# Four edits around a mixture-of-experts layer: z1 joined to the experts' result before W3, value weights centred by matmul, scans and a division in other places

## The chip, the cores and the metric

The kernel is one program on all 8 cores of one Trainium2 chip. The metric is device time in microseconds (us) of the slowest core. Each core has a TensorE (PE) for matmuls, a VectorE (DVE), a ScalarE (ACT), a GpSimd (POOL), and a SyncE (SP) that here only issues DMAs. The engines run their own instruction streams in order and wait for each other through semaphores.

## The reference, cut to what matters

Two layers, each with attention and a feed-forward part, on `x` of shape (4, 256, 256). Ahead of each of the four parts stands the same conditioning, a scan over the 256 tokens in both directions (`_bi_wkv`), whose result `z` is the part's input:

```python
a = a * decay + exp(k) * v          # numerator's scan, forward and in reverse
b = b * decay + exp(k)              # denominator's scan, forward and in reverse
z = sigmoid(r) * (num / max(den, 1e-8)) * (0.8 + 0.2 * tf)

x = x + attention0(z0)              # 16 heads
x = x + ffn0(z1)                    # the part that the change is about
x = x + rwkv_attention(z2)          # 32 heads of 8 channels
x = x + fp8_linear(z3)

def ffn0(z1):
    logits = z1.reshape(b, -1) @ switch_w.T + switch_b      # router: needs all of z1
    gate, top = top_k(softmax(logits), 2)
    o = sum over the 2 chosen experts of gate * (w2 @ gelu(w1 @ z1 + b1) + b2)
    return (z1 + o) @ w3.T + b3

# in rwkv_attention the heads' output y is normalised over the 8 channels of a head:
yn = (y - mean(y)) / sqrt(var(y) + eps) * gamma + beta
```

The mean over a head's channels can be taken out of the value weights ahead of time, so that `y - mean(y)` comes out of the matmuls directly. The kernel does this: `wvc` holds the centred value weights.

## The kernel before, in words

Two cores share one of the four batch entries: both compute layers 0 to 2 for all 256 tokens, and layer 3 and the last part for their own 128 tokens (`OWN`). Channels lie on the 128 partitions in two blocks (`NB`, index `k`), tokens along the free dimension. Nothing is pipelined over tiles: each engine has one hand-written sequence, and the order of the lines under `@block.tensor`, `@block.vector`, `@block.scalar` and `@block.gpsimd` is the order of the work.

`scan(l, m, back, k)` on VectorE is one scan of layer `l` for the numerator (`m` = 0) or the denominator (`m` = 1), forward (line 964) or backward (line 962), for channel block `k`. Layer 3's results lie in `fwd_odd` and `bwd_odd`.

The stretch that the change touches runs as follows. TensorE applies Wo of layer 0 (line 736). VectorE ends layer 2's scans (signal `num_scans2`), TensorE begins to add up layer 2's numerator with identity matmuls (`second_num`, line 727), and as soon as `z1` is there it does the router's matmuls (line 751). VectorE and TensorE then pass the router's small results to and fro (lines 1144 to 1186): logits, the two largest, their experts' weights (`chosen`, line 775), block-diagonal weight tiles `bd`. TensorE does the experts' first matmuls (line 790), ScalarE the Gelu (line 519), TensorE the second matmuls (line 800, signal `e_full`). `W3 @ (z1 + o)` is accumulated in two banks together with the residual `x1` (line 769): `third` (line 765) applies W3 to `z1`, line 810 applies W3 to the experts' result `zF`, of which ScalarE copies block 0 out of its bank (line 524) and VectorE block 1 (line 1202). When a bank is complete (`w3_full`), ScalarE takes its sigmoid (line 528), VectorE makes `z2` from it (line 1216), and TensorE starts the next part (line 839).

In free places VectorE also makes `wvc` (a reduction at line 1095, a combination at 1192) and `wbf`, the last layer's weights (lines 1196 and 1198). GpSimd adds up layer 3's scans (lines 383 to 388) and multiplies by the reciprocal (lines 392 and 393). The names that a row shows are those of buffers: `zF` is `rec`, `zpad` (z2) is `k_heads`, `w16` is `ratio`, `x1` and `x2` are `xc`.

Of the kernel before, what the change touches and what calls it, by code (L numbers as in the profile page):

```python
# [30 lines left out]
P = 128  # L31
# [41 lines left out]
CONSTS = {"ident": P, "mean8": P, "ones": P, "negd": P, "negi": P, "smask": P, "diagm": 32,  # L73
# [26 lines left out]
def build(nc, d):  # L100

    with ExitStack() as ctx:
        def sb(name, shape, dt=F32):
            return ctx.enter_context(nc.sbuf_tensor(name, shape, dt))
# [83 lines left out]
        wvm = sb("wvm", [P, NB * H1])  # L188
# [51 lines left out]
        def bk(i):  # L240
            return bank[i // 2][:, 512 * (i % 2):512 * (i % 2) + 512]
# [66 lines left out]
        def _(pool):  # L308
# [80 lines left out]
            pool.wait_ge(s["rec"], 3)  # L389
            pool.wait_ge(s["num_sum3"], 1)  # L390
            pool.wait_ge(s["den_max3"], 1)
            G.tensor_tensor(own_eukv[:], own_eukv[:], own_rec[:], ALU.mult)
            G.tensor_tensor(own_euk[:], own_euk[:], own_rec[:], ALU.mult).then_inc(s["rec_used"], 1)

        @block.scalar
        def _(act):
# [134 lines left out]

            act.wait_ge(s["r1_full"], 1)
# [35 lines left out]
        def _(pe):  # L568
# [171 lines left out]

            pe.wait_ge(s["num_scans2"], 1)
# [22 lines left out]
            def third(o, k):  # L764
                mm(bk(SUM_BANK[o])[:, 0:T], mat("w3")[:, k, o * P:(o + 1) * P], z1[:, k], start=False, stop=False)

# [5 lines left out]
            third(0, 0)  # L772
# [4 lines left out]
            third(0, 1)  # L777
# [4 lines left out]

            pe.wait_ge(s["bd1"], 1)
# [9 lines left out]
            third_residual(1)  # L793
# [51 lines left out]
            def rwkv_scores(kb):  # L845
                if kb == 0:
                    pe.wait_ge(s["rm"], 1)
                    pe.wait_ge(s["kown"], 1)
                    pe.wait_ge(s["experts0"], 1)
                    pe.wait_ge(s["experts1"], 1)  # L850
# [86 lines left out]
        def _(dve):  # L937
# [15 lines left out]
            def after(n):  # L953
                dve.wait_ge(s["vec_step"], n)
# [139 lines left out]
            dve.wait_ge(s["in_rwkv"], 16)  # L1094
            wvm_ready = step(V.reduce_sum(wvm[:], mat("v1").rearrange("p k (h c) -> p (k h) c", c=D1), axis=X))
# [43 lines left out]
            dve.wait_ge(s["own_padded"], 1)  # L1139
            scans(3, 1, False)  # L1140
            scan(3, 0, False, 0)
# [38 lines left out]
            for k in range(TOPK):  # L1180
# [10 lines left out]
            after(wvm_ready)  # L1191
            V.scalar_tensor_tensor(wvc[:].rearrange("p k (h c) -> p (k h) c", c=D1), inner(wvm[:], D1), -1.0 / D1,
                                   mat("v1").rearrange("p k (h c) -> p (k h) c", c=D1), ALU.mult,
                                   ALU.add).then_inc(s["wvc"], 1)
            dve.wait_ge(s["w16"], 1)
            link(V.tensor_scalar(w16[:].bitcast(U16), w16[:].bitcast(U16), 0x017F, 7, ALU.bitwise_and,
                                 ALU.logical_shift_left))
            V.tensor_scalar(wbf[:].rearrange("p k o -> p (k o)"), w16[:].bitcast(F16), 256.0, None,
                            ALU.mult).then_inc(s["wbf"], 1)
# [6 lines left out]
            scans(3, 1, True).then_inc(s["scan_done"], 1)  # L1206
            scan(3, 0, False, 1)
# [79 lines left out]
            dve.wait_ge(s["rec_used"], 3)  # L1287
            V.scalar_tensor_tensor(rat3[:], own_euk[:], 2.0, own_eukv[:], ALU.subtract,
# [36 lines left out]
def shared_arrays(h):  # L1325
# [4 lines left out]
    weights = np.stack([by_partition(m.T).reshape(P, NB * C) for m in mats], axis=1)  # L1330
# [6 lines left out]
    made = {"ident": np.eye(P), "mean8": same / D1, "ones": np.ones((P, P)),  # L1337
# [57 lines left out]
```

## Time and profile before

| | |
|---|---|
| time, median of 3 runs | 82.48 us (82.44 to 82.48) |
| the profiled execution's own time | 82.76 us |
| its span, first to last instruction, slowest core (core 1) | 81.0 us; the others 80.1 to 80.6 us |
| busy: PE, VectorE, ScalarE, GpSimd | 67.6, 67.3, 51.7, 23.9 us |
| chain that ended last, by engine | PE 46%, VectorE 30%, ScalarE 11%, DMA 5%, issue 4% |

PE and VectorE are each busy for 83% of the span and hand the work to each other; the chain that ended last goes from one to the other, with ScalarE between. A matmul of float32 data appears as two instructions. Matmuls are pipelined: a row's duration is longer than the distance to the next start.

### The profile page before, as it was taken

The numbers are of one execution on the slowest core, as the hardware profiler recorded it, in microseconds if no ns is written. First come the engines' busy times: TensorE is split into PE (matmuls) and PEld (weight loads), VectorE is DVE, ScalarE is ACT, GpSimd is POOL, SyncE is SP. The second block draws the span as 40 slices with busy tenths as digits, with TensorE's granted clock in tenths as the row PEclk, the third lists the DMA queues.
The fourth block names the chain that finished last, engine by engine and source line by source line (L and its number), as shares of the span: only waits on it lengthen the run. The fifth ranks groups of instructions, "written<-read, shape, count | busy, mean of one in ns | idle before, by whom it ended". The sixth has DMA issues, their size and how long they took to land.

```text
span 81.0 us, 1748 instructions; the slowest of 8 cores (80.1 to 81.0 us)
## 1 busy us (share of the span) xinstructions
PE 67.6 (83%) x651; PEld 44.8 (55%) x651; DVE 67.3 (83%) x170; ACT 51.7 (64%) x120; POOL 23.9 (29%) x32
## 2 busy tenths in 40 slices
PE   4994498689999779999899999999799999877120
PEld 1332275277656336455776656538497897766010
DVE  0069999999995997999699978899899898965780
ACT  0650645959999996999849974556826059569200
POOL 7200000000099999990382000000000640084000
PEclk9999999999999999999999999999999999999955
DMA  0619899999895000005999960000000000000001
GB/s 1 198 7 250 214 273 288 331 340 348 258 376 180 4 0 0 0 0 69 190 202 223 219 138 4 8 0 0 0 0 0 8 0 0 8 0 4 0 0 65
DMA packets 2458, 8.51 MB, mean 105 GB/s; under 512 B 530, under 2 KB 1298, under 8 KB 1938
## 3 DMA queue, kind: packets, MB, share of 16 engines
q1 hardware_dynamic: 1872, 6.17, 25.1%
q0 software_dynamic: 288, 2.10, 13.2%
q10 hardware_dynamic: 290, 0.14, 0.6%
q8 instruction: 5, 0.08, 0.4%
q14 instruction: 3, 0.02, 0.1%
HBM read 8.27 MB, written 0.13 MB: 104 GB/s over the span
## 4 chain that ended last, share of the span: by engine, by line
PE 46%; DVE 30%; ACT 11%; DMA 5%; issue 4%; DVEq 0%
ACT probs L463 5%; DMA small<-in_small 5%; DVE bwd_even L962 4%; PE bank L583 4%; PE bank L624 4%; PE bank L828 3%; DVE fwd_even L964 3%; DVE row_max L1064 3%; PE bank L577 3%; PE bank L858 3%; PE bank L839 3%; PE bank L657 2%; PE bank L696 2%; PE bank L751 2%; PE bank L822 2%
## 5 line engine op out<-in xcount | busy, mean ns | idle before, releaser
L413 ACT ACTIVATE wmask<-consts,numbers 128x128 f32<-128x128 f32 x32 | 9.9, 392 | 0.8 <-DVE numbers L1035 0.8
L407 ACT ACT_TABLE_LOAD x6 | 7.7, 1283 | 2.4 <-issue 2.3
L330 POOL TENSOR_TENSOR eu<-eu,fk 128x512 f32<-128x512 f32 x2 | 2.9, 1463 | 19.8 <-DVE bwd_odd L962 19.8
L577 PE MATMUL bank<-consts_bf 128*128 128x512 bf16 x24 | 6.7, 381 | 0.6 <-DVE q_heads L1071 0.4
L383 POOL TENSOR_TENSOR fwd_odd<-fwd_odd,bwd_odd 128x256 f32<-128x256 f32 x1 | 0.6, 633 | 20.3 <-PE bank L858 20.3
L964 DVE TENSOR_TENSOR_SCAN fwd_even<-numbers,seq 128x256 f32<-128x256 f32 x8 | 6.5, 823 | 0.0
L590 PE MATMUL bank<-still 128*128 128x512 bf16 x15 | 5.6, 540 | 1.1 <-POOL still L318 1.1
L463 ACT ACTIVATE probs<-bank 128x1024 f32<-128x1024 f32 x6 | 5.8, 1021 | 0.8 <-PE bank L583 0.8
L1256 DVE TENSOR_TENSOR probs<-bank,wmask 128x1024 f32<-128x1024 f32 x4 | 4.8, 1220 | 0.6 <-PE bank L858 0.6
L962 DVE TENSOR_TENSOR_SCAN bwd_even<-seq,numbers 128x255 f32<-128x255 f32 x8 | 5.1, 661 | 0.0
L962 DVE TENSOR_TENSOR_SCAN bwd_odd<-seq,numbers 128x255 f32<-128x255 f32 (+1 forms) x8 | 5.1, 669 | 0.0
L964 DVE TENSOR_TENSOR_SCAN fwd_odd<-numbers,seq 128x256 f32<-128x256 f32 (+1 forms) x8 | 5.0, 671 | 0.0
L1056 DVE TENSOR_REDUCE row_max<-bank 128x4 f32<-128x1024 f32 x4 | 4.8, 1212 | 0.0
L577 PEld LDWEIGHTS bank<-consts_bf 128*128 128x128 bf16 x24 | 2.2, 97 | 3.9 <-DVE q_heads L1071 1.5
L590 PEld LDWEIGHTS bank<-still 128*128 128x128 bf16 x15 | 1.9, 131 | 4.0 <-issue 2.7
L624 PE MATMUL bank<-z,weights 128*128 128x256 f32 x16 | 3.9, 386 | 0.2 <-DVE z L1029 0.2
L979 DVE TENSOR_SCALAR numbers<-small 128x8 f32<-128x8 f32 x1 | 0.2, 172 | 4.5 <-DMA small<-in_small 4.5
L624 PEld LDWEIGHTS bank<-z,weights 128*128 128x128 f32 x16 | 2.9, 190 | 1.1 <-DVE z L1029 0.6
L583 PE MATMUL bank<-k_heads,q_heads 32*128 32x256 f32 (+1 forms) x64 | 3.5, 341 | 0.0
L583 PE MATMUL bank<-q_heads,k_heads 32*128 32x256 f32 (+1 forms) x64 | 3.5, 341 | 0.0
L1064 DVE TENSOR_REDUCE row_max<-bank 128x8 f32<-128x1024 f32 x2 | 2.4, 1220 | 0.9 <-PE bank L583 0.9
L583 PEld LDWEIGHTS bank<-k_heads,q_heads 32*128 32x128 f32 x64 | 2.4, 185 | 1.1 <-issue 1.1
(246 smaller groups left out, 182.1 us busy)
## 6 DMA issues: line engine op xcount, KB each, us to landing
switch<-in_switch SPq DMA_DIRECT2D x1, 2048.0 KB, 15.6
wmask<-in_own POOLq DMA_DIRECT2D x2, 1024.0 KB, 12.2
weights<-in_weights SPq DMA_DIRECT2D x1, 1280.0 KB, 18.0
weights<-in_weights SPq DMA_DIRECT2D x1, 768.0 KB, 7.0
weights<-in_weights SPq DMA_DIRECT2D x1, 512.0 KB, 10.3
consts<-in_consts SPq DMA_DIRECT2D x1, 405.5 KB, 7.9
fk<-in_fside SPq DMA_DIRECT2D x1, 256.0 KB, 3.5
x<-in_x SPq DMA_DIRECT2D x1, 256.0 KB, 4.0
```

The source lines that it names most:

```text
L407: A.add_instruction(mybir.InstLoadActFuncSet(name=nc.get_next_instruction_name(), act_func_set_id=which))
L413: A.activation(wmask[:, h], const("negd"), ACT.Exp, scale=lam[:, h:h + 1]).then_inc(s["wmask"], 1)
L463: A.activation(probs[:, 2 * u + rp], pair(base + 2 * rp)[:].rearrange("p (b n) -> p b n", b=2), ACT.Exp, scale=D0 ** -0.5).then_inc(s["pro ...
L577: mm(four(base + g, n), identb, mask[kind].unsqueeze(1).to_broadcast([P, 512 // n, n]), start=True, stop=False)
L583: last = mm(four(base + g, n)[:, b], left(rows, e, c), right(rows, e, c), start=False, stop=(b == len(blocks) - 1), tile_position=(32 * g, 0))
L590: mm(bk(at), still[:, 0:P], still[:], start=True, stop=True)
L624: last = mm(bk(at)[:, 0:T], mat(name + "0")[:, k, o * P:(o + 1) * P], z0[:, k], start=(k == 0), stop=(k == NB - 1))
L962: return V.tensor_tensor_scan(b, seq[:, m, k, 1:T][:, ::-1], decay.to_broadcast([P, T - 1]), 0.0, ALU.add, ALU.mult)
L964: return V.tensor_tensor_scan(f, decay.to_broadcast([P, T]), seq[:, m, k], 0.0, ALU.mult, ALU.add)
L1056: V.reduce_max(wide_max(kb, rp), pair(base + 2 * rp)[:].rearrange("p (g e t) -> p g e t", g=2, e=2), axis=X).then_inc(s["max_done"], 1)
L1064: V.reduce_max(narrow_max(rp), pair(base + 2 * rp)[:].rearrange("p (g k e t) -> p g k e t", g=2, k=NB, e=2), axis=X).then_inc(s["max_done" ...
L1256: V.tensor_tensor(masked[:, n].rearrange("p r n -> p (r n)"), pair((4, 0)[n % 2])[:], wmask[:, h:h + 8].rearrange("p h t -> p (h t)"), ALU ...
```

## The change

1. `z1` is added to the experts' result on VectorE, in the instruction that takes it out of its bank, for both blocks (signal `ffn`), and W3 is applied once: the four `third` matmuls and ScalarE's copy of block 0 are gone, and the residual of block 1 stands where the second `third` was.
2. `wvc` comes from four float32 matmuls of 128 columns on TensorE, v1's weights against a constant `centre`, and a ScalarE copy. The reduction and the combination on VectorE are gone; the constants' DMA grows by 128 columns (64 KB).
3. Layer 3's forward denominator scan of block 0 moves ahead, to where the reduction was; a forward numerator scan moves up with it; the two backward denominator scans stand on both sides of the experts' addition.
4. `wbf`'s second step moves from VectorE to ScalarE, and GpSimd multiplies the denominator by its reciprocal as soon as that is there, ahead of the numerator's sum.

```diff
@@ gpsimd
             G.tensor_scalar(own_euk[:], own_euk[:], 1e-8, None, ALU.max).then_inc(s["den_max3"], 1)
+            pool.wait_ge(s["rec"], 3)
+            pool.wait_ge(s["den_max3"], 1)
+            G.tensor_tensor(own_euk[:], own_euk[:], own_rec[:], ALU.mult).then_inc(s["rec_used"], 1)
             pool.wait_ge(s["scan_done"], SCANS_DONE[3, 0])
...
-            G.tensor_tensor(own_eukv[:], own_eukv[:], own_rec[:], ALU.mult)
-            G.tensor_tensor(own_euk[:], own_euk[:], own_rec[:], ALU.mult).then_inc(s["rec_used"], 1)
+            G.tensor_tensor(own_eukv[:], own_eukv[:], own_rec[:], ALU.mult).then_inc(s["num3"], 1)
@@ scalar
+            act.wait_ge(s["wv_full"], 1)
+            A.activation(flat(wvc[:]), bk(4), ACT.Copy).then_inc(s["wvc"], 1)
             act.wait_ge(s["below"], 1)
...
-            act.wait_ge(s["b2s"], 1)
-            act.wait_ge(s["e_full"], 1)
-            A.activation(zF[:, 0], bk(4)[:, 0:T], ACT.Identity, bias=b2s[:]).then_inc(s["experts0"], 1)
             load(SIGMOID_SET)
...
+            act.wait_ge(s["w_bits"], 1)
+            A.activation(wbf[:].rearrange("p k o -> p (k o)"), w16[:].bitcast(F16), ACT.Copy,
+                         scale=256.0).then_inc(s["wbf"], 1)
             act.wait_ge(s["r1_full"], 1)
@@ tensor
+            pe.wait_ge(s["in_rwkv"], 16)
+            pe.wait_ge(s["in_consts"], 16)
+            for k in range(NB):
+                for o in range(NB):
+                    last = mm(bk(4)[:, k * C + o * P:k * C + (o + 1) * P], mat("v1")[:, o, k * P:(k + 1) * P],
+                              const("centre"), start=True, stop=True)
+            last.then_inc(s["wv_full"], 1)
             pe.wait_ge(s["num_scans2"], 1)
             second_num(0, 1)
...
             third_residual(0)
-            third(0, 0)
...
-            third(0, 1)
+            third_residual(1)
...
-            third_residual(1)
             pe.wait_ge(s["bd2"], 1)
...
-            third(1, 0)
-            for k in range(NB):
-                pe.wait_ge(s[f"experts{k}"], 1)
+            for k in range(NB):
+                pe.wait_ge(s["ffn"], k + 1)
                 for o in range(NB):
-                    if (k, o) == (0, 1):
-                        third(1, 1)
                     last = mm(bk(2 + o)[:, 0:T], mat("w3")[:, k, o * P:(o + 1) * P], zF[:, k],
@@ vector
             take(1)
-            dve.wait_ge(s["in_rwkv"], 16)
-            wvm_ready = step(V.reduce_sum(wvm[:], mat("v1").rearrange("p k (h c) -> p (k h) c", c=D1), axis=X))
+            dve.wait_ge(s["own_padded"], 1)
+            scan(3, 1, False, 0)
             max_into_q(1)
...
-            scans(3, 1, False)
-            scan(3, 0, False, 0)
+            scan(3, 1, False, 1)
+            scans(3, 0, False)
             dve.wait_ge(s["lg_full"], 1)
...
             num_times(1)
-            after(wvm_ready)
-            V.scalar_tensor_tensor(wvc[:]...
-            dve.wait_ge(s["w16"], 1)
...
-            dve.wait_ge(s["e_full"], 2)
-            V.tensor_scalar(zF[:, 1], bk(5)[:, 0:T], b2s[:], None, ALU.add).then_inc(s["experts1"], 1)
-            dve.wait_ge(s["num2"], NB)
-            for k in range(NB):
-                quotient(2, k)
-            scans(3, 1, True).then_inc(s["scan_done"], 1)
-            scan(3, 0, False, 1)
+            scan(3, 1, True, 0)
+            dve.wait_ge(s["b2s"], 1)
+            for k in range(NB):
+                dve.wait_ge(s["e_full"], k + 1)
+                V.scalar_tensor_tensor(zF[:, k], bk(4 + k)[:, 0:T], b2s[:], z1[:, k], ALU.add,
+                                       ALU.add).then_inc(s["ffn"], 1)
+            dve.wait_ge(s["num2"], NB)
+            for k in range(NB):
+                quotient(2, k)
+            scan(3, 1, True, 1).then_inc(s["scan_done"], 1)
+            dve.wait_ge(s["w16"], 1)
+            V.tensor_scalar(w16[:].bitcast(U16), w16[:].bitcast(U16), 0x017F, 7, ALU.bitwise_and,
+                            ALU.logical_shift_left).then_inc(s["w_bits"], 1)
             dve.wait_ge(s["ratio"], 2 * NB)
```

On TensorE, between Wo of layer 0 and the router, the program before has these rows (`zT` is the attention's output, `switch` the router's weights, the identity is in `consts`):

```order
L736 MATMUL bank<-zT,weights 128x256 x4
L727 MATMUL bank<-fwd_even,consts 128x256
L727 MATMUL bank<-eu,consts 128x256
L751 MATMUL bank<-switch,z 32x256 x16
L727 MATMUL bank<-bwd_even,consts 128x256
```

and the changed one has these:

```order
L737 MATMUL bank<-zT,weights 128x256 x4
L746 MATMUL bank<-consts,weights 128x128 x4
L728 MATMUL bank<-fwd_even,consts 128x256
L728 MATMUL bank<-eu,consts 128x256
L759 MATMUL bank<-switch,z 32x256 x16
```

Four matmuls now stand in front of the second numerator's and the router's.

On TensorE, from the router's last small matmul (the one from `hot`) to the start of the next part, before:

```order
L775 MATMUL bank<-hot,consts 128x68
L765 MATMUL bank<-z,weights 128x256
L790 MATMUL bank<-z,bd 32x256 x16
L769 MATMUL bank<-xc,consts 128x256
L800 MATMUL bank<-probs,bd 32x256 x16
L765 MATMUL bank<-z,weights 128x256
L810 MATMUL bank<-rec,weights 128x256
L765 MATMUL bank<-z,weights 128x256
L810 MATMUL bank<-rec,weights 128x256 x3
```

and in the changed program:

```order
L779 MATMUL bank<-hot,consts 128x68
L774 MATMUL bank<-xc,consts 128x256
L795 MATMUL bank<-z,bd 32x256 x16
L804 MATMUL bank<-probs,bd 32x256 x16
L811 MATMUL bank<-rec,weights 128x256 x4
```

Of six matmuls behind the experts' second ones four are left, and the residual's has taken the place of a `third`.

On VectorE, in layer 0's attention, the difference at the place of the reduction is this piece:

```order
 L1071 TENSOR_TENSOR q_heads<-q_heads,bank 128x2x256
 L1056 TENSOR_REDUCE row_max<-bank 128x2x2
-L1095 TENSOR_REDUCE wvm<-weights 128x64
+L964 ISA
+L964 SCALAR_TENSOR_TENSOR fwd_odd<-numbers,seq 128x256
 L1071 TENSOR_TENSOR q_heads<-q_heads,bank 128x2x256
 L964 SCALAR_TENSOR_TENSOR fwd_even<-numbers,seq 128x256 x2
```

A scan of layer 3 has come in where the reduction went out.

## Rows read from the trace of the kernel before

**Rows 1.** The chain that ended last, in order: start, us, what

```profile
44.56 1.13 PE bank L727 x4
...
56.86 0.48 ACT sig L528
```

**Rows 2.** Timeline of PE, Wo to router: start, us, engine, line

```profile
42.58 1.89 PE L736 MATMUL bank<-zT,weights 128*128 128x256 f32 x8
...
45.10 0.59 PE L727 MATMUL bank<-eu,consts 128*128 128x256 f32 x2
45.62 1.93 PE L751 MATMUL bank<-switch,z 128*32 128x256 f32 x32
```

**Rows 3.** Timeline of PE, matmuls of 128 columns and what follows

```profile
60.09 1.06 PE L822 MATMUL bank<-zaug,weights 128*128 128x128 f32 x8
60.98 1.03 PE L828 MATMUL bank<-wvc,zaug 128*128 128x256 f32 x4
```

**Rows 4.** Timeline of PE, experts' second matmuls to the next part

```profile
53.05 1.15 PE L800 MATMUL bank<-probs,bd 32*32 32x256 f32 x32
...
54.82 0.70 PE L810 MATMUL bank<-rec,weights 128*128 128x256 f32 x2
...
55.79 1.46 PE L810 MATMUL bank<-rec,weights 128*128 128x256 f32 x6
57.09 0.59 PE L590 MATMUL bank<-still 128*128 128x512 bf16 x2
```

**Rows 5.** Timeline of ScalarE, its copy of the experts' result

```profile
54.30 0.47 ACT L524 ACTIVATE rec<-bank,b2s 128x256 f32<-128x256 f32 x1 [0.81 <-PE bank L800]
```

**Rows 6.** Timeline of VectorE in the same layer, idle time in brackets

```profile
53.18 0.68 DVE L1192 SCALAR_TENSOR_TENSOR wvc<-wvm,weights 128x512 f32<-128x512 f32 x1
...
54.80 0.75 DVE L1111 SCALAR_TENSOR_TENSOR ratio<-eu 128x256 f32<-128x256 f32 x2
55.47 1.26 DVE L962 TENSOR_TENSOR_SCAN bwd_odd<-seq,numbers 128x255 f32 x2
...
57.47 0.88 DVE L1216 SCALAR_TENSOR_TENSOR k_heads<-sig,numbers,ratio 128x256 f32<-128x256 f32 x2 [0.16 <-ACT sig L528]
```

**Rows 7.** Timeline of VectorE around the place of the reduction

```profile
31.05 0.67 DVE L1095 TENSOR_REDUCE wvm<-weights 128x64 f32<-128x512 f32 x1
32.15 0.69 DVE L1071 TENSOR_TENSOR q_heads<-q_heads,bank 128x512 f32<-128x512 f32 x1 [0.42 <-PE bank L640]
32.75 2.42 DVE L964 TENSOR_TENSOR_SCAN fwd_even<-numbers,seq 128x256 f32<-128x256 f32 x2
...
39.00 0.86 DVE L1107 COPY zaug<-bank 128x256 f32<-128x256 f32 x2 [0.16 <-PE bank L664]
```

**Rows 8.** Timeline of GpSimd over the same time

```profile
30.50 1.27 POOL L350 TENSOR_TENSOR eu<-eu,rec 128x512 f32<-128x512 f32 x1
31.73 1.28 POOL L351 TENSOR_TENSOR eu<-eu,rec 128x512 f32<-128x512 f32 x1
```

**Rows 9.** Timelines of ScalarE and PE, exponentials and weighted sums

```profile
34.58 3.86 ACT L463 ACTIVATE probs<-bank 128x1024 f32<-128x1024 f32 x4
...
38.31 1.06 PE L664 MATMUL bank<-probs,vaug 128*32 128x128 f32 x32
```

**Rows 10.** Timelines of ScalarE and VectorE at the places of the small edits

```profile
13.88 2.44 ACT L413 ACTIVATE wmask<-consts,numbers 128x128 f32<-128x128 f32 x8 [0.81 <-DVE numbers L1035]
...
49.78 0.21 ACT L513 ACTIVATE sgp<-below 128x8 f32<-128x8 f32 x1 [1.70 <-DVE below L1158]
...
60.29 0.88 ACT L534 ACTIVATE rest<-bank,small 128x128 f32<-128x128 f32 x3 [1.79 <-PE bank L839]
...
74.35 0.42 DVE L1288 SCALAR_TENSOR_TENSOR sig<-eu 128x256 f32<-128x256 f32 x1
```

**Rows 11.** Core 0: stretch, length, then busy us of PE, PEld, DVE, ACT, POOL, PE's clock

```profile
76.00:78.00 2.00, 0.40 (x4) 0.24 (x4) 1.94 (x9) 0.00 (x0) 0.00 (x0) 1.00 0.00 0
```

**Rows 12.** Core 1, the slowest, the same stretch

```profile
76.00:78.00 2.00, 0.49 (x4) 0.35 (x4) 1.96 (x12) 0.00 (x0) 0.00 (x0) 0.71 0.00 0
```

More of the change, by code:

```diff
@@ L71 @@
 NSMALL = LESS_COL + 2
-CONSTS = {"ident": P, "mean8": P, "ones": P, "negd": P, "negi": P, "smask": P, "diagm": 32,
+CONSTS = {"ident": P, "mean8": P, "centre": P, "ones": P, "negd": P, "negi": P, "smask": P, "diagm": 32,
           "bdm": 8, "place": P, "iota": 1, "negj": 1, "eps": 1}
@@ L187, in build @@
         wvc = sb("wvc", [P, NB, C])
-        wvm = sb("wvm", [P, NB * H1])
         zpad = reuse(ke, 0, "p (k t) -> p k t", n=NB * (T + 1), k=NB)
@@ L388, in _ @@
             G.tensor_tensor(own_eukv[:], own_eukv[:], own_sum[:, 0], ALU.add).then_inc(s["num_sum3"], 1)
-            pool.wait_ge(s["rec"], 3)
             pool.wait_ge(s["num_sum3"], 1)
-            pool.wait_ge(s["den_max3"], 1)
-            G.tensor_tensor(own_eukv[:], own_eukv[:], own_rec[:], ALU.mult)
-            G.tensor_tensor(own_euk[:], own_euk[:], own_rec[:], ALU.mult).then_inc(s["rec_used"], 1)
+            G.tensor_tensor(own_eukv[:], own_eukv[:], own_rec[:], ALU.mult).then_inc(s["num3"], 1)
         @block.scalar
@@ L762, in _ @@
             second_num(1, 2).then_inc(s["num_sum2"], 1)
-            def third(o, k):
-                mm(bk(SUM_BANK[o])[:, 0:T], mat("w3")[:, k, o * P:(o + 1) * P], z1[:, k], start=False, stop=False)
             def third_residual(o):
@@ L781, in turned @@
                 return slice(32 * i, 32 * i + 32), slice(32 * n, 32 * n + 32)
+            pe.wait_ge(s["wvc"], 1)
             pe.wait_ge(s["bd1"], 1)
@@ L848, in rwkv_scores @@
                     pe.wait_ge(s["kown"], 1)
-                    pe.wait_ge(s["experts0"], 1)
-                    pe.wait_ge(s["experts1"], 1)
+                    pe.wait_ge(s["ffn"], NB)
                     pe.wait_ge(s["rdec"], NB)
@@ L1137, in _ @@
                                        ALU.mult).then_inc(s["z1"], 1)
-            dve.wait_ge(s["own_padded"], 1)
-            scans(3, 1, False)
-            scan(3, 0, False, 0)
+            scan(3, 1, False, 1)
+            scans(3, 0, False)
             dve.wait_ge(s["lg_full"], 1)
@@ L1190, in _ @@
             num_times(1)
-            after(wvm_ready)
-            V.scalar_tensor_tensor(wvc[:].rearrange("p k (h c) -> p (k h) c", c=D1), inner(wvm[:], D1), -1.0 / D1,
-                                   mat("v1").rearrange("p k (h c) -> p (k h) c", c=D1), ALU.mult,
-                                   ALU.add).then_inc(s["wvc"], 1)
-            dve.wait_ge(s["w16"], 1)
[L1196 to L1199, printed above, removed]
+            scan(3, 1, True, 0)
             dve.wait_ge(s["b2s"], 1)
-            dve.wait_ge(s["e_full"], 2)
-            V.tensor_scalar(zF[:, 1], bk(5)[:, 0:T], b2s[:], None, ALU.add).then_inc(s["experts1"], 1)
+            for k in range(NB):
+                dve.wait_ge(s["e_full"], k + 1)
+                V.scalar_tensor_tensor(zF[:, k], bk(4 + k)[:, 0:T], b2s[:], z1[:, k], ALU.add,
+                                       ALU.add).then_inc(s["ffn"], 1)
             dve.wait_ge(s["num2"], NB)
@@ L1287, in _ @@
             dve.wait_ge(s["rec_used"], 3)
+            dve.wait_ge(s["num3"], 1)
             V.scalar_tensor_tensor(rat3[:], own_euk[:], 2.0, own_eukv[:], ALU.subtract,
@@ L1329, in shared_arrays @@
             h["L1_attn_Wr"], h["L1_attn_Wk"], h["L1_attn_Wv"], h["L1_attn_Wg"], h["L1_attn_Wo"]]
-    weights = np.stack([by_partition(m.T).reshape(P, NB * C) for m in mats], axis=1)
+    weights = np.stack([by_partition(m if n == "v1" else m.T).reshape(P, NB * C) for n, m in zip(MATS, mats)], axis=1)
     swt = h["L0_ffn_switch_w"].reshape(E, 8, 32, NB, P)
@@ L1336, in shared_arrays @@
     same = t[:, None] // D1 == t[None, :] // D1
-    made = {"ident": np.eye(P), "mean8": same / D1, "ones": np.ones((P, P)),
+    made = {"ident": np.eye(P), "mean8": same / D1, "centre": np.eye(P) - same / D1, "ones": np.ones((P, P)),
             "negd": np.where(ahead > 0, 1 - ahead, NEVER), "negi": np.broadcast_to(-t, (P, P)), "smask": same,
```

## The prediction

> **What bounds the kernel now.** I read the chain that ended last first, then the timelines of PE, VectorE and ScalarE around each edit. The chain [rows 1] runs over TensorE's first numerator matmul at 44.56, which waits for the scans that VectorE has just ended, over the router and the experts, and to ScalarE's sigmoid at 56.86. Inside that stretch the engines pass small results to each other and nothing overlaps the chain, so a TensorE instruction ahead of the router's matmuls moves all that follows, and so does one between the experts and that sigmoid. The reader is to see two places: the start of the router's matmuls at 45.62 [rows 2], which gets later, and the run of W3 matmuls from 54.82 to 57.09 [rows 4], which gets shorter. The rest of the change lies beside the chain.
>
> **Cost: the centring matmuls.** Matmuls of 256 columns start 0.217 apart (six instructions from 55.79 to 57.09 [rows 4]). Wo's eight start at 42.58 [rows 2], so TensorE could start something else at 42.58 + 8 x 0.217 = 44.31; it starts at 44.56 [rows 1], because the scans end then. These 0.25 us are idle and the only cover that the new work has. Four float32 matmuls of 128 columns are eight instructions. Eight of that shape with weights of the same size take 60.98 - 60.09 = 0.89 from their first start to the next group's [rows 3]. The first numerator matmul then starts at 44.31 + 0.89 = 45.20. Its scans are long done by then, so it does not pay the slower start after idle time: before, its two instructions took 45.10 - 44.56 = 0.54, now 0.43. The second numerator's start 45.63, and the router's 0.52 later, as before (45.62 - 45.10 [rows 2]): 46.15. Against 45.62 the router is **0.53 later**. Bounds: 0.89 - 0.25 = 0.64 if the slower start is paid anyway; for the price itself, 0.89 is from the same shape, and at worst the eight cost as much as 256 columns each, 1.73, which makes 1.37.
>
> Layer 0's scores and sums are ahead of this, and z1 is made while the centring matmuls run.
>
> **Gain: W3 once.** Of the four `third` matmuls only those on the chain count. The first stood in a wait for `hot`. The second's place is taken by the residual of block 1, of the same shape, so the experts' first matmuls start as before. The residual's old place, between the experts' two groups, becomes free, but the second half of the second group waits for the second Gelu anyway: I take 0, at most 0.1. Behind the experts ScalarE's copy started at 54.30 and took 0.47 [rows 5], and W3 on it started at 54.82 [rows 4]. Now VectorE does it. It is free: where `wvc`'s combination started at 53.18 [rows 6] stands one scan of 0.6 (two took 1.26 [rows 6]), so to 53.8. An operation of this kind and size takes 0.48 (two in 0.88, 0.40 apart [rows 6]), so block 0 is done at 54.75 to 54.78 and W3 starts at about 54.79, 0.03 sooner; block 1 is done 0.4 later, when TensorE is still at block 0. Between that start and the sigmoid there were four pairs of instructions, one of them a `third`: 54.82, 0.54 for the first after idle time, the `third`, then 55.79 and 56.22, whose end releases ScalarE at 56.86. Now there are three. One pair is 0.43. Together **0.46 sooner**, with 0.43 to 0.50 as bounds, 0.6 with the Gelu's 0.1.
>
> z2 follows its sigmoid by 57.47 - 56.86 = 0.61 with VectorE free [rows 1, 6]. Is it free now? Block 1's addition starts at 54.67, two quotients cost 55.47 - 54.80 = 0.67 [rows 6], so the second backward scan starts at 55.74, ends its turn at 56.34, and the bit operation on `w16` adds 0.3: 56.65. z2 is due at 56.40 + 0.61 = 57.01. The cover is about 0.3 us; without it each tenth counts in full.
>
> **Edits that I cost at nothing.** ScalarE's copy of `wvc` stands ahead of an activation that waited 1.70 us [rows 10]. `wbf` on ScalarE stands ahead of one that waited 1.79 us [rows 10]; either is one operation of 512 elements, under 0.7 us, and neither slack is reduced by the shifts above by more than 0.5. GpSimd's earlier multiplication saves 0.7 us ahead of VectorE's quotient at 74.35, which shows no wait for it [rows 10]. The constants' DMA brings 64 KB more: the first reader, ScalarE's masks, was released by VectorE at 13.88 and not by the DMA [rows 10]; a later start of some tenths would still be caught by the idle time behind it.
>
> **The moved scan.** This is the edit that could hurt. Where the reduction took 0.67 at 31.05 there is now a scan, and VectorE then waited 0.42 us for TensorE [rows 7]. A scan costs 0.6 when GpSimd is idle. But the two scans from 32.75 took 2.42 together [rows 7], 1.16 more than the pair at 55.47, and GpSimd was working then; it also works at 31.05, on operations of 1.27 and 1.28 us that follow one another without a gap [rows 8]. I take it that the scan stands until the operation that it meets is over, 30.50 + 1.27 = 31.77, and then takes 0.55: done at 32.32, the next VectorE operation starts at about 32.25 instead of 32.15, 0.10 late. Bounds: nothing (done at 31.7 like the reduction), and 1.82 (2.42 less one free scan), which makes it 0.65 late. Behind it are scores, then ScalarE's exponentials, which end at 38.44, while TensorE needs the last of them half-way through its 32 matmuls that start at 38.31, at about 38.7 [rows 9]. So about 0.2 us is covered. GpSimd's next operation is held back in turn, and with it the pair of scans at 32.75, by 0.4 by the same reckoning; they lead to VectorE's copies at 39.00, which had 0.16 to wait [rows 7] and whose readers on TensorE first do four transposes for ScalarE's half. I take 0 for both.
>
> The Trainium skill's page "SBUF — State Buffer", section "Who interferes with whom", says that a VectorE instruction with two SBUF inputs and a GpSimd instruction that reads SBUF exclude each other, for the whole instruction. By that rule the scan waits for GpSimd where the reduction, with one input, did not; the 2.42 us agree with it. By the rule the price of the scan is 1.2 to 1.3 us and the sum stays as it is; by the row of a free scan it is 0.6 and the sum is also the same, since 0.1 is covered.
>
> **Sum.** 0.53 - 0.46 = +0.07 us. On the profiled execution (82.76 us with a span of 81.0) that gives 82.83; the runs' median lies 0.28 lower, at 82.48, and the forecast for it is **82.55**. A measurement of this kernel tells about 0.2%, 0.165 us, from no change.
>
> **Rivals.**
> - *The scan's wait comes through (slower).* VectorE's operation at 32.15 is up to 0.65 late, 0.2 of it covered: +0.45, 83.0. It decides from a lateness of about 0.3. For it: GpSimd's two operations leave no gap, and a scan could lose twice. Against it: the pair that met two operations lost 1.16 in all. If the copies at 39.00 are hit as well, 83.1. Chance 0.17.
> - *The centring costs more, or the W3 run gives less (slower).* If the slower start is paid and GpSimd or a semaphore costs VectorE 0.1 at 54.27, the net is +0.2, 82.7. With 256-column prices it is 83.4. Chance 0.11.
> - *More comes back (faster).* The residual's place between the experts' groups gives its 0.1, and the last four matmuls run at the full clock on the slowest core. In the stretch that holds them the granted clock was 1.00 on core 0 and 0.71 on core 1 [rows 11, 12]: for part of it core 1 was down from 2.4 to 1.2 GHz, after TensorE had waited for VectorE's rounding steps. Such a shift is worth some 0.1 to 0.2 on that core, and a tenth's change in when work ends could bring it or take it. Time 82.3. For it: the cores differ in it already. Against it: nothing near the end changes. Chance 0.16.
> - *Forecast*: the two terms nearly cancel, 82.35 to 82.65. Chance 0.56.
>
> **How the numbers follow.** Within 0.2% is 82.32 to 82.65, the forecast's own range: 0.56. Slower are the first two rivals, 0.28; faster the third, 0.16. The range reaches from 82.25 to 82.95, which leaves out the last of the slower cases.
>
> **What would show it.** Right: the centring matmuls directly behind Wo's, the router's first matmul about 0.5 later against Wo's start, ScalarE's sigmoid 0.4 to 0.5 sooner against the experts' second group, a scan of about 1.2 us at 31, and the exponentials and copies at their old times. Wrong: the first exponential after the masks later than 34.6, idle time of TensorE ahead of the transposes at 39.7, VectorE without idle time before z2, or a clock below 1 between 48 and 58, where TensorE has more gaps than before.

## The result: 0.24 us faster, from a place that the prediction had passed over

The changed kernel takes 82.32 us (median of 13 runs), the kernel before 82.50 us in runs on the same chip (13 runs). The ratio is 0.9971 (95% interval 0.9963 to 0.9978), 0.24 us less (0.18 to 0.30). It is worked out from the fast runs alone, without the one slow run of the 13 (83.67 us, two cores of one die longer at a lower clock), so it is not the quotient of the two medians, which lie 0.18 apart. The prediction said 82.55 us, +0.07; the sign was wrong.

In the profile of after the slowest core is core 4, with a span of 80.5 us (before: 81.0 on core 1). The chain of work that ended last, from Wo to the next part (start, us, what):

```profile
43.00 1.29 PE bank L737 x6
44.29 0.89 PE bank L746 x8
45.18 0.87 PE bank L728 x4
...
53.40 1.26 PE bank L804 x32
54.66 0.49 DVE rec L1194
...
55.20 1.58 PE bank L811 x6
56.80 0.48 ACT sig L526
...
57.42 0.50 DVE k_heads L1211
```

The centring matmuls stand in it with 0.89 us, and between the experts and W3 it goes over VectorE's addition. Before, the chain stayed on TensorE there, over one of the `third` matmuls:

```profile
54.20 0.63 PE bank L765 x2
54.83 0.69 PE bank L810 x2
```

ScalarE's copy ended beside it, at 54.77 [rows 5]. TensorE's timeline of the same stretches (start, us, engine, line, idle time in brackets):

```profile
42.40 1.89 PE L737 MATMUL bank<-zT,weights 128*128 128x256 f32 x8
44.13 1.05 PE L746 MATMUL bank<-consts,weights 128*128 128x128 f32 x8
45.02 0.60 PE L728 MATMUL bank<-fwd_even,consts 128*128 128x256 f32 x2
...
45.98 1.93 PE L759 MATMUL bank<-switch,z 128*32 128x256 f32 x32
...
53.40 1.15 PE L804 MATMUL bank<-probs,bd 32*32 32x256 f32 x32 [0.57 <-ACT probs L520]
55.20 1.99 PE L811 MATMUL bank<-rec,weights 128*128 128x256 f32 x8 [0.64 <-DVE rec L1194]
```

From Wo's start to the router's are 3.58 us (before 45.62 - 42.58 = 3.04 [rows 2]). From the experts' second matmuls to W3 are 1.80 us (before 54.82 - 53.05 = 1.77 [rows 4]), and from W3 to the sigmoid 1.60 (before 56.86 - 54.82 = 2.04 [rows 1, 4]).

The early part, VectorE and then GpSimd [rows 7, 8]:

```profile
30.87 1.27 DVE L964 TENSOR_TENSOR_SCAN fwd_odd<-numbers,seq 128x256 f32 x1
32.06 0.66 DVE L1071 TENSOR_TENSOR q_heads<-q_heads,bank 128x512 f32<-128x512 f32 x1
32.64 2.73 DVE L964 TENSOR_TENSOR_SCAN fwd_even<-numbers,seq 128x256 f32<-128x256 f32 x2
```

```profile
30.33 1.26 POOL L349 TENSOR_TENSOR eu<-eu,rec 128x512 f32<-128x512 f32 x1
31.55 1.66 POOL L350 TENSOR_TENSOR eu<-eu,rec 128x512 f32<-128x512 f32 x1
```

The scan takes 1.27 us, and GpSimd's operation behind it 1.66 in place of 1.28.

Up to here the change costs 0.12 us. The rest lies near the end, where the prediction had looked at nothing but one quotient. VectorE before, core 1:

```profile
72.23 0.34 DVE L1278 SCALAR_TENSOR_TENSOR eu<-bank,numbers,eu 128x128 f32<-128x128 f32 x1
73.62 0.29 DVE L1281 TENSOR_TENSOR eu<-eu 128x128 f32<-128x128 f32 x1 [1.05 <-ACT eu L559]
```

and after, core 4:

```profile
72.17 0.34 DVE L1273 SCALAR_TENSOR_TENSOR eu<-bank,numbers,eu 128x128 f32<-128x128 f32 x1
73.18 0.29 DVE L1276 TENSOR_TENSOR eu<-eu 128x128 f32<-128x128 f32 x1 [0.67 <-ACT eu L560]
```

The second row of each is `yr[1]`, the second product with `rstd` (in the part of the kernel that normalises the heads' output; `rstd` is the reciprocal root, from ScalarE, line 559 before and 560 after). The timeline puts the whole idle time down to ScalarE. The chain takes it apart (a row with DVEq is VectorE's sequencer, here with a wait of its own). Before:

```profile
72.83 0.32 ACT eu L559
73.15 0.03 issue
73.17 0.02 DVEq L1280
73.19 0.42 issue
73.62 0.29 DVE eu L1281
...
75.01 0.29 ACT sig L565
```

and after:

```profile
72.77 0.32 ACT eu L560
...
73.44 1.28 ACT L406
...
74.73 0.29 ACT sig L566
```

Before, VectorE's wait (L1280) was satisfied at 73.17 and the product started only at 73.62: 0.42 us of "issue", waiting for nothing that the profile shows. After, that is gone, and what ends last ahead of the last sigmoid is ScalarE's own table load.

The cores start at different times, so the two executions are compared by the distance between rows, the median over the eight cores. These repeat to about 0.01 us:

| stretch, us | before | after | change |
|---|---|---|---|
| VectorE's first operation to Wo | 38.11 | 38.11 | 0 |
| Wo to the router | 3.04 | 3.58 | +0.535 |
| router to the experts' second matmuls | 7.42 | 7.42 | 0 |
| these to layer 2's sigmoid | 3.81 | 3.40 | -0.41 |
| sigmoid to `r1` (TensorE's first matmul of it) | 1.35 | 1.35 | 0 |
| `r1` to the end of `rstd[1]` on ScalarE | 14.93 | 14.93 | 0 |
| end of `rstd[1]` to `yr[1]` | 0.48 | 0.10 | -0.38 |
| `yr[1]` to the last sigmoid | 1.40 | 1.55 | +0.15 |
| last sigmoid to the last four matmuls | 2.49 | 2.49 | 0 |

The changes add up to -0.10. The last four matmuls and the output behind them take 1.11 us on some cores and up to 1.30 on others, in both kernels.

### The profile page after: what moved, and what is told of

Its sections match the earlier page's. It is cut to its first block, busy times and chain, and to the rows that moved or that the text cites. A ratio compares the mean times of both kernels' runs of the same rounds, so it can differ in the third digit from the quotient of the medians.

```text
span 80.5 us, 1749 instructions; the slowest of 8 cores (80.1 to 80.5 us)
## 1 busy us (share of the span) xinstructions
PE 66.4 (83%) x651; PEld 44.4 (55%) x651; DVE 66.9 (83%) x168; ACT 52.1 (65%) x121; POOL 24.3 (30%) x32
## 4 chain that ended last, share of the span: by engine, by line
PE 49%; DVE 26%; ACT 14%; DMA 4%; issue 3%; DVEq 0%; ACTq 0%
ACT probs L462 5%; DMA small<-in_small 4%; PE bank L584 4%; PE bank L625 4%; PE bank L829 3%; DVE fwd_even L964 3%; DVE bwd_even L962 3%; DVE row_max L1064 3%; PE bank L578 3%; PE bank L858 3%; PE bank L840 3%; PE bank L658 2%; PE bank L697 2%; PE bank L759 2%; PE bank L823 2%
## 5 line engine op out<-in xcount | busy, mean ns | idle before, releaser
L964 DVE TENSOR_TENSOR_SCAN fwd_odd<-numbers,seq 128x256 f32<-128x256 f32 (+1 forms) x8 | 5.7, 749 | 0.0
```

The source lines that it names most:

```text
L964: return V.tensor_tensor_scan(f, decay.to_broadcast([P, T]), seq[:, m, k], 0.0, ALU.mult, ALU.add)
```

## The experiments

All ratios are against the kernel before, in runs on the same chip, with 95% intervals. "The gap" is the time from the end of `rstd[1]` to `yr[1]`, 0.48 us before and 0.10 after. Two theories at first: A, GpSimd's late multiplication, which stood at 72.35 to 73.08 on core 0 where the product started at 72.99, holds VectorE, and the change moves it away; B, the gap comes from elsewhere.

**GpSimd's multiplication early, in the kernel before.** Part 4 of the change alone:

```diff
+            G.tensor_tensor(own_euk[:], own_euk[:], own_rec[:], ALU.mult).then_inc(s["rec_used"], 1)
             pool.wait_ge(s["scan_done"], SCANS_DONE[3, 0])
...
-            G.tensor_tensor(own_euk[:], own_euk[:], own_rec[:], ALU.mult).then_inc(s["rec_used"], 1)
```

> The kernel before with one edit: GpSimd multiplies layer 3's denominator by its reciprocal as soon as that is there, ahead of the numerator's sum. Theory A (VectorE's first operation of the last normalisation, with two inputs in SBUF, stood until GpSimd's last multiplication was over): the gap between ScalarE's last reciprocal root and that operation falls from 0.48 to 0.10 us, the last sigmoid gains some 0.15 less because ScalarE's table load then ends last, and the time falls by 0.22 us (ratio 0.9973). Theory B (the gain comes from W3 once or from the scans' places, the multiplication is off the chain as I had costed it): ratio 1.000, gap still 0.48.

**The multiplication late, in the changed kernel.** The same lines the other way round.

> The changed kernel with that one edit undone: both multiplications at the end again. Theory A: gap 0.48 again, and what is left of the change costs 0.53 - 0.41 = 0.12 us against the kernel before: ratio 1.0015. Theory B: still faster than before, ratio 0.997.

**A GpSimd instruction that only writes, or one that also reads, behind the changed kernel's last multiplication:**

```diff
             G.tensor_tensor(own_eukv[:], own_eukv[:], own_rec[:], ALU.mult).then_inc(s["num3"], 1)
+            G.memset(scratch[:, 2:6], 0.0)
```

and in the other kernel `G.tensor_tensor(scratch[:, 1], scratch[:, 0], scratch[:, 0], ALU.mult)` in the memset's place.

> The changed kernel with a GpSimd operation added behind the last multiplication, a memset of 1024 columns (about 0.95 us) that reads nothing. Theory A in the form that only GpSimd operations that read SBUF hold VectorE's two-input operation back: gap 0.10, same time as the changed kernel. If any GpSimd work holds it back: gap 0.7 to 0.8, 0.4 us or more slower than the changed kernel.

> The changed kernel with a GpSimd multiplication of 256 columns (0.73 us) added behind the last one, on tiles that nothing else uses, so that no data is shared. Theory A (a port, not a datum): the gap is 0.4 to 0.5 again and 0.2 us of the gain goes, a time equal to the mult-late kernel. If the wait in the kernel before was one for data or a semaphore of the late multiplication: gap 0.10, same time as the changed kernel.

| kernel | median us | ratio | gap ahead of `yr[1]` | `yr[1]` takes |
|---|---|---|---|---|
| early alone | 82.51 | 0.999 (0.9974 to 1.0005) | 0.48 | 0.29 |
| late in the changed | 82.54 | 0.9992 (0.9978 to 1.0007) | 0.10 | 0.61 |
| writes | 82.37 | 0.9973 (0.9958 to 0.9989) | 0.10 | 0.29 |
| reads | 82.37 | 0.9971 (0.9952 to 0.9991) | 0.10 | 0.44 |

Theory A fell as an explanation of the gap: with the multiplication early the gap stayed, as the chain of that kernel shows (core 0; GpSimd's last operation there ended at 72.39):

```profile
72.25 0.32 ACT eu L559
...
72.60 0.02 DVEq L1280
72.62 0.42 issue
73.04 0.29 DVE eu L1281
```

But with the multiplication late in the changed kernel something else appeared. VectorE and then GpSimd, core 0:

```profile
73.16 0.61 DVE L1276 TENSOR_TENSOR eu<-eu 128x128 f32<-128x128 f32 x1 [0.67 <-ACT eu L560]
```

```profile
72.22 0.73 POOL L391 TENSOR_TENSOR eu<-eu,rec 128x256 f32<-128x256 f32 x1
72.90 0.73 POOL L392 TENSOR_TENSOR eu<-eu,rec 128x256 f32<-128x256 f32 x1
```

The product starts on time and takes 0.61 us: it ends at 73.77, 0.15 after GpSimd's operation (73.63). With the reading dummy it ended at 73.27, 0.15 after that one (73.13); the writing one, which ran from 72.73 to 73.68 over the whole product, did nothing to it. The hold of the reading dummy did not reach the time (0.9971, where that of the late multiplication had been expected): from `yr[1]` to the last sigmoid took 1.55 us, as in the changed kernel, because ScalarE's table load ends last there anyway. So there are two separate delays at this place, GpSimd's hold and the gap, and either covers the other. In the kernel before, the product ended at 73.28 because of the gap; the hold alone would have kept it until 73.08 + 0.15 = 73.23.

The Trainium skill, page "SBUF — State Buffer", section "Who interferes with whom", says that a VectorE instruction with two SBUF inputs contends with a GpSimd instruction that reads SBUF and not with one that only writes it, and calls this contention an exclusive lock. The traces agree, on both counts: 0.44 and 0.61 us against an operation that reads, 0.29 against the one that only writes.

**The gap: a place in VectorE's stream?** New theory C: VectorE has a stall at a fixed place in its instruction stream, and the change made the stream shorter ahead of the product. Counted in the traces, with the waits that stand as instructions of their own, the product is VectorE's instruction 188 before and 186 after, on all eight cores. Instructions themselves arrive by DMA (the page's part 3 of after: queue, kind, packets, MB, share):

```profile
q14 instruction: 3, 0.02, 0.1%
```

In the kernel before, a fetch of 8,192 bytes starts on queue 14 at 73.64, 0.65 us after the delayed product. The test adds waits that are long satisfied, in VectorE's idle time ahead of layer 2's sigmoid, and changes no work:

```diff
             dve.wait_ge(s["ratio"], 2 * NB)
+            dve.wait_ge(s["in_small"], 16)
+            dve.wait_ge(s["ek"], 1)
             dve.wait_ge(s["zpad_padded"], 1)
```

Two of them in the kernel before:

> The kernel before, with two waits that are long satisfied added to VectorE's stream, at a place where it idles for layer 2's sigmoid. Theory of the place in the stream: VectorE has an issue stall of 0.38 us at one fixed instruction of its stream, which is the second rstd product in the kernel before and came two instructions earlier in the changed one. Here it falls on the instruction two places ahead of that product, in VectorE's idle time, so the gap ahead of the product goes from 0.48 to 0.10 us. But GpSimd's two late multiplications still lie there, and the product is then held until 0.15 us after the second of them ends (0.61 us in place of 0.29, as in the run with the multiplication late): from the end of rstd to the end of the product 0.72 us in place of 0.77, and the kernel within 0.1 us of before. Rival, the gap depends on other work that the change removed: the gap stays 0.48 us. Total in both cases 0.998 to 1.001 of before; the gap tells them apart.

Two of them and the early multiplication, in the kernel before:

> The kernel before, with both the early multiplication on GpSimd and the two satisfied waits on VectorE: nothing of the centring or of W3 is changed. Theory of two causes that cover each other (issue stall by place, and GpSimd's hold): the gap ahead of the second rstd product is 0.10 us and the product takes 0.29 us; from it to the last sigmoid 1.55 us, since ScalarE's table load ends last then; Wo to the end about 0.22 us shorter than before, ratio about 0.9973, while each of the two alone (early multiplication 0.999; satisfied waits) gives nothing. Rival, the gap depends on other work that the change removed: gap 0.48 us and ratio 0.999 to 1.000.

Two of them in the changed kernel:

> The changed kernel with the same two satisfied waits on VectorE. Theory of the place in the stream: the stall stands on the second rstd product again, the gap is 0.48 us, the time from the product to the last sigmoid 1.40 us, and the kernel is 0.22 us slower than the changed one, 82.5 to 82.6 us, ratio to before 0.999 to 1.001. Rival, the gap depends on work that the change removed: the gap stays 0.10 us and the ratio 0.997.

Three in the changed kernel (`bwd_padded` as the third):

> The changed kernel with three satisfied waits on VectorE, one more than in the run before, where the stall stood one instruction behind the second rstd product (0.413 us from its start to the next one's, in place of 0.272). Theory of the place in the stream: with three it stands on the product itself, the gap ahead of it is 0.48 us, the next instruction follows after 0.21 us, and from the product to the last sigmoid 1.40 us; 0.22 us slower than the changed kernel, about 82.55 us, ratio 1.000. Rival, the two waits of the run before delayed VectorE in another way: the gap stays 0.10 us.

| kernel | median us | ratio | gap | `yr[1]` takes | `yr[1]` to sigmoid |
|---|---|---|---|---|---|
| before + 2 | 82.48 | 0.999 (0.9978 to 1.0002) | 0.10 | 0.61 | 1.72 |
| before + 2, early | 82.30 | 0.9974 (0.9959 to 0.9989) | 0.10 | 0.29 | 1.55 |
| after + 2 | 82.38 | 0.9981 (0.997 to 0.9992) | 0.10 | 0.29 | 1.61 |
| after + 3 | 82.60 | 1.0007 (0.999 to 1.0023) | 0.48 | 0.29 | 1.40 |

Theory C holds. Two empty waits take the gap out of the kernel before, three put it back into the changed one, to the hundredth. After + 2 missed: the stall stood one instruction behind the product. The traces show why. Two added waits make only one instruction more there, three make two, so the product is instruction 187 in after + 2 and 188 in after + 3. With that count all kernels agree: the gap is there where the product is number 188 (before, early alone, after + 3), and it is not at 186 (the changed kernel, late in the changed, writes, reads), 187 (after + 2) or 189 (before + 2, with and without the early multiplication). In the changed kernel number 188 is the second instruction behind the product; it starts 0.33 us after the one ahead of it, 0.32 in the kernel before, so no stall shows there. The chains of after + 2 and then after + 3 (core 0 each):

```profile
72.92 0.04 issue
72.96 0.29 DVE eu L1278
73.25 0.12 issue
73.37 0.30 DVE eu L1280
```

```profile
73.07 0.02 DVEq L1278
73.09 0.42 issue
73.51 0.29 DVE eu L1279
```

In before + 2 the fetch on queue 14 started at 72.16, 1.5 us earlier, so it moved as well. But the product did not wait for this fetch: in the kernel before it starts 0.63 to 0.66 us after the product, on all eight cores. That the stall has to do with the supply of instructions is a guess from its fixed place; no run took the fetch away, and what the stall is stays open.

And the two causes cover each other. In the kernel before, the early multiplication alone gives nothing in the trace, the moved stall alone 0.06 us, both together -0.38 + 0.15 = -0.23 us. "Before + 2, early" has nothing of the centring, of W3 or of the scans, and its time is 0.21 us below before's. VectorE there, core 0:

```profile
73.05 0.29 DVE L1283 TENSOR_TENSOR eu<-eu 128x128 f32<-128x128 f32 x1 [0.67 <-ACT eu L559]
```

**The centring alone, W3 alone**, each in the kernel before:

```diff
+            for k in range(NB):
+                for o in range(NB):
+                    last = mm(bk(4)[...], mat("v1")[...], const("centre"), start=True, stop=True)
```

> The kernel before with the value weights centred on TensorE, and nothing else of the change. Wo to the router 3.576 us (+0.535). VectorE's stream is two instructions shorter ahead of the second rstd product, so by the theory of the place the gap there goes to 0.10 us, while GpSimd's late multiplication now holds the product (0.61 us): 0.06 us comes back. Sum +0.48 us: about 83.05 us, ratio 1.0058. Rival, the gap belongs to W3's part or the scan's: it stays 0.48 us, ratio 1.0065.

```diff
-            third(1, 0)
...
+                V.scalar_tensor_tensor(zF[:, k], bk(4 + k)[:, 0:T], b2s[:], z1[:, k], ALU.add,
+                                       ALU.add).then_inc(s["ffn"], 1)
```

> The kernel before with z1 added to the experts' result on VectorE and W3 applied once, and nothing else of the change. From the experts' second matmuls to layer 2's sigmoid 3.40 us in place of 3.81 (-0.41). VectorE's stream is one instruction longer ahead of the second rstd product: by the theory of the place the stall falls on the wait ahead of the product, which VectorE spends idle, and the gap is 0.10 us, with the product held by GpSimd (0.61 us): another 0.06 us. Sum -0.47 us: about 82.1 us, ratio 0.9943. Rival, the gap belongs to the centring or the scan: it stays 0.48 us, ratio 0.995. If each part were worth the same alone as in the change, the two parts would give +0.02 us, where the change gives -0.16 in the trace.

The centring alone: 83.01 us, ratio 1.005 (1.0036 to 1.0064); Wo to the router 3.58, gap 0.10 with the product held (it is instruction 186 there), as expected. W3 alone: 82.55 us, ratio 0.9996 (0.9981 to 1.001), where 0.9943 was expected. The gap was 0.10 (the product is instruction 189), and the sigmoid did come 0.41 us earlier, but from it to `r1` took 1.79 us in place of 1.35. VectorE there, core 0:

```profile
54.12 0.87 DVE L1191 SCALAR_TENSOR_TENSOR rec<-bank,b2s,z 128x256 f32<-128x256 f32 x2
54.91 0.75 DVE L1099 SCALAR_TENSOR_TENSOR ratio<-eu 128x256 f32<-128x256 f32 x2
55.57 1.26 DVE L950 TENSOR_TENSOR_SCAN bwd_odd<-seq,numbers 128x255 f32 x2
56.75 0.67 DVE L952 TENSOR_TENSOR_SCAN fwd_odd<-numbers,seq 128x256 f32 x1
57.33 0.86 DVE L1206 SCALAR_TENSOR_TENSOR k_heads<-sig,numbers,ratio 128x256 f32<-128x256 f32 x2
```

There is no idle time ahead of `z2` (`k_heads`): three scans stand between the addition and it, and VectorE sets the time. In the changed kernel one scan stands there, with 0.43 us to spare.

**The scans back at their old places**, in the changed kernel; and, in a second kernel, only the early one back (the first edit below, with that scan in the group behind `z1`):

```diff
-            scan(3, 1, False, 0)
             max_into_q(1)
...
-            scan(3, 1, True, 0)
...
-            scan(3, 1, True, 1).then_inc(s["scan_done"], 1)
+            scans(3, 1, True).then_inc(s["scan_done"], 1)
+            scan(3, 0, False, 1)
```

> The changed kernel with all of layer 3's scans back at their places of before (the centring and W3 stay as changed). W3 alone gave layer 2's sigmoid 0.41 us earlier and VectorE lost all of it, since its multiplication by that sigmoid then waited for its own three scans. Theory that the moved scans are what lets W3's gain through: from the sigmoid to r1 1.35 us becomes 1.9 to 2.0 (two scans of 0.6 us come after the quotients, less the idle time of 0.43 us there, plus what the order of the mask operation does), the kernel 82.8 to 83.0 us, ratio 1.004. Rival, the scans' places cost nothing either way, as the prediction had it: ratio 0.997.

> The changed kernel with only the early scan taken back from its place between the two maxima's operations to the group behind z1, which then holds four scans. VectorE idles 0.9 us there in the changed kernel ahead of the router's result, since the centring delays the router: if that covers the fourth scan (0.58 us), no stretch changes and the ratio stays 0.997; small to Wo shorter by nothing, as another bound holds there. Rival, the scans there delay the router's mask operation: 0.1 to 0.2 us slower, ratio 0.999.

All back: 82.98 us, ratio 1.0051 (1.0037 to 1.0066), sigmoid to `r1` 1.99 us (+0.64), and all else as in the changed kernel. The early one back: 82.43 us, ratio 0.9988 (0.9976 to 1.0), no stretch changed, where a ratio of 0.997 was expected; its interval and the changed kernel's overlap. So in the trace the scan's place in layer 0 is worth nothing, and the one taken out from between the quotients and `z2`, with the one put ahead of the addition, are what lets W3's 0.41 through.

**The centring behind W3**, in the changed kernel, in the place of two bursts that keep TensorE busy:

```diff
-            keep_warm(2, 4)
+            for k in range(NB):
+                for o in range(NB):
+                    last = mm(bk(4)[...], mat("v1")[...], const("centre"), start=True, stop=True)
+            last.then_inc(s["wv_full"], 1)
```

> The changed kernel with the four centring matmuls moved from the path ahead of the router to behind the W3 matmuls, in the place of two bursts that keep TensorE warm, and ScalarE's copy of the centred weights after them. If the 0.535 us between Wo and the router is all that the centring costs, and the 0.41 us that W3 gives comes without it: Wo to the router 3.04 us again, the rest as in the changed kernel, 0.53 us shorter than it, about 81.8 us, ratio to before 0.991. Rival, VectorE's or ScalarE's work ahead of the router ends later than TensorE would start: at most 0.2 us comes back, ratio 0.995.

**That, and busy work ahead of the last four matmuls; and the busy work in the changed kernel alone:**

```diff
+            keep_warm(8, 4)
             pe.wait_ge(s["masked"], 4)
             pe.wait_ge(s["wbf"], 1)
```

> The changed kernel with the centring behind the W3 matmuls (81.88 us) and eight short matmuls into an unused bank ahead of the last four, to keep TensorE busy while it waits for VectorE's last scale. If the half clock of the last four matmuls on some cores (1.30 us from their start to the last output in place of 1.11) sets the slowest core's end: all cores show 1.11 us and the kernel is 0.1 to 0.15 us faster, about 81.75 us, ratio 0.990. Rival, the clock is not held up by this, or the slowest core is slow by its start: no change, ratio 0.992.

> The changed kernel with eight short matmuls ahead of the last four. Theory that part of what the times show beyond the trace's stretches (0.24 us against 0.10 to 0.16) is the half clock of the last four matmuls on the slowest core: here all eight cores take 1.11 us from those matmuls to the last output, and the kernel is 0.1 to 0.2 us faster than the changed one, ratio 0.995 to 0.996. Rival, the slowest core is set by when it starts: ratio 0.997.

The centring behind W3: 81.88 us, ratio 0.9919 (0.9902 to 0.9936), Wo to the router 3.04 again, nothing else changed. With the busy work as well: 81.72 us, ratio 0.9889 (0.9863 to 0.9915), the best kernel here; the two intervals overlap, so the second step isn't shown. In the changed kernel the busy work brings 82.27 us, ratio 0.9968 (0.9955 to 0.9981), where the changed one has 0.9971. It does what it should to the clock, as core 0 shows from 76 to 78 us (length, busy PE, PEld, DVE, ACT, POOL, TensorE's clock), after and then with busy work:

```profile
76.00:78.00 2.00, 0.59 (x4) 0.34 (x4) 1.76 (x10) 0.00 (x0) 0.00 (x0) 0.68 0.00 0
```

```profile
76.00:78.00 2.00, 0.84 (x7) 0.24 (x4) 1.95 (x11) 0.00 (x0) 0.00 (x0) 1.00 0.00 0
```

All eight cores then take 1.11 us for the last part, and the time doesn't show it; 0.995 to 0.996 was expected.

## Why the prediction was wrong, step by step

- **Bound and chain**: right. Between Wo and `z2` the chain is the one described.
- **Cost of centring, 0.53**: right, 0.535. The eight instructions took 0.89, and the slower start was not paid again.
- **Gain of W3, 0.46**: 0.41. The term that was mis-sized is the start of W3. I let TensorE follow VectorE's addition after its 0.48 us and had W3 0.03 us sooner; it follows 0.54 us after the addition's start, and W3 starts 0.03 us later than before (1.80 us behind the experts' second matmuls in place of 1.77). The rest, one pair of instructions, was 0.44 against 0.43.
- **`z2` with VectorE free, cover 0.3**: right for the changed kernel, 0.43. What I did not work out is what makes it free: the scans that the change took away from there. With them 0.64 us is lost.
- **The moved scan**: right. It took 1.27 us (1.2 to 1.3 forecast), VectorE's next product came 0.10 us late (27.77 in place of 27.67 after the first operation), and nothing of it reached Wo. The pair behind was 0.31 us longer, where 0.4 was forecast.
- **Edits that I cost at nothing**: this is the step that failed. "GpSimd's earlier multiplication saves 0.7 us ahead of VectorE's quotient at 74.35, which shows no wait for it" looked at the reader of the result alone. The operation that it moves away from is the product 0.7 us earlier, which shares GpSimd's time; and that product had 1.05 us of idle time ahead of it, of which 0.42 began after its wait was satisfied. I counted VectorE's instructions in work and not as a stream, so I did not see that two fewer ahead of the product move that stall. Two effects, neither worth over 0.06 us alone, are worth 0.23 together. The other small edits cost nothing, as said: no stretch around them changed.
- **Rivals**: "More comes back" had the right sign and the wrong cause; that its 82.3 is what was measured is luck. Its "nothing near the end changes" was wrong, and the clock of the last matmuls, which it rested on, brings nothing that the times show. The two slower rivals did not come: the scan's lateness stayed at 0.10 us, and the centring cost what the forecast had; W3 gave less by 0.05 us, too little to decide the sign.

The stretches give 0.535 - 0.41 - 0.38 + 0.15 = -0.10 us, the times -0.24 (-0.30 to -0.18). The difference of 0.14 stays open. Part of it may lie in the metric, which takes the slowest core: in the three kernels that have the changed one's stretches (writes, reads, the early scan back) the span averaged over the eight cores and over the runs that enter the ratio fell by 0.13, 0.15 and 0.11 us, close to the stretches, and the slowest core's by 0.21, 0.21 and 0.10. Kernels whose stretches are alike in the trace, such as the changed one and the one with only the early scan back, lie at 0.9971 and 0.9988, so about 0.1 us may belong to what varies between builds or runs outside these rows. The busy work before the last matmuls gives all cores the full clock there and leaves the time where it was (0.9968), which speaks against their clock as the cause, to within some 0.1 us.

## What to carry to other kernels

- Where the chain has an "issue" of several tenths behind a wait that is over, look for what it belongs to before costing anything near it. If it is a place in the stream, adding or removing instructions anywhere ahead moves it, by a gain or a loss that has nothing to do with the work. Empty waits tell; count in the trace how many instructions they have become.
- When two delays end at about the same time, undoing one shows nothing. Test them two by two.
- A result that comes sooner is worth only what the engine that reads it has free; cost the reader's queue for the part alone, and the parts of a change together.

## What the runs showed of the hardware

- VectorE stalls about 0.38 us at one fixed place of its stream, here its instruction 188. The stall shows as 0.42 of issue, and adding or removing instructions ahead changes what it falls on. Inside idle time it costs nothing. The Trainium skill, page "Runtime: NRT & Kernel Launch", section "Instruction fetch mechanics", says that crossing a block boundary of the instruction memory is mostly hidden. No run here shows whether the stall is such a crossing. The stall was hidden in most of the kernels here, with a gap of 0.10 us; in the kernel before, in the one with the early multiplication and in after + 3 it was not, with 0.48.
- A VectorE product of two SBUF operands that starts while GpSimd's two-input operation runs ends 0.15 us after it (0.61 and 0.44 us in place of 0.29), unless its own 0.29 us end later, as in the kernel before.
- A fixed table load of 1.28 us on ScalarE is the next bound of the stretch that got shorter: of the 0.38 us gained it takes 0.15 back.
